# Spreading a pair's relation products over chunks 7 to 31 of the next pair

## The chip, the cores and the metric

The kernel runs on one core of a Trainium2 chip. The metric is the device time of one execution in microseconds. Engines: PE (TensorE, the matmuls), PEld (its weight loads), DVE (VectorE), ACT (ScalarE), POOL (GpSimd) and SP (SyncE).

## The reference, cut to what matters

A relational graph convolution with a residual. There are N = 6250 nodes with 128 features, E = 200000 edges sorted by destination, and R = 65 relations.

```python
seg = dst * R + edge_type
sums = segment_sum(x[src], seg, N * R).reshape(N, R, 128)
cnt = segment_sum(ones, seg, N * R).reshape(N, R, 1)
agg = sums / maximum(cnt, 1.0)
h = einsum('nri,rio->no', agg, W_rel) + x @ W_root + bias + x @ W_res + b_res
h = relu((h - mean(h)) * rsqrt(var(h) + EPS) * gamma + beta)     # over the nodes
out = layernorm(x + h)                                           # over the features
```

## The kernel before, in words

**Chunks, groups, pairs, tiles.** The 200000 edges are cut into 1563 chunks of 128. 16 chunks are a group, 32 chunks a pair (49 pairs, the last with 27 chunks), and 128 chunks a tile (13 tiles, the last with 27 chunks). Below, c is a chunk, p its pair, i = c % 32 its place in the pair, and k = c % 128 its place in the tile.

**One chunk.** POOL gathers the 128 source rows of the chunk from a table in HBM into one of 18 buffers xg (line 521, one indirect DMA per chunk; a row is 256 wide, the value split in a high and a low part). It may issue the gather of chunk c once PE has finished chunk c - 17, since a buffer is used for its own chunk and for the one after (line 520). DVE makes a one-hot matrix `onehot` of the edges' segments, scaled by 1/count (line 1003, in `one_hot`); it has 10 buffers, so it waits until PE has finished chunk c - 9. PE multiplies the two (`aggregate`, lines 626 and 632; line 632 is the carry of the chunk before, which the first chunk of a group lacks) into one of six PSUM banks ps. ACT copies the bank into the big buffer agg at a dynamic offset (line 759, `evacuate`).

**One pair.** agg has two halves; pair p fills one of them while PE works on the other. When the chunks of pair p - 1 are all copied out, PE multiplies each of the 65 relation matrices with that pair's sums (`transform`, line 656, 128x144, two instructions a product). These products are cut into pieces that stand behind the chunks' aggregations of pair p, in PE's own program order:

```python
aggregate(c)
if p >= 1 and i >= 2:
    n = pair_len(p) - 2
    lo, hi = R * (i - 2) // n, R * (i - 1) // n
    if hi > lo:
        transform(p - 1, lo, hi)
```

The first piece waits (lines 642 to 653) for the copies of pair p - 1, for DVE's additions of earlier groups (`h_add`) and, in some pairs, for what else uses the same PSUM bank. The last piece, behind chunk 31, releases `trans_ps`. DVE then adds the two groups of the pair to H (`add_group`, lines 1021 and 1026), at its own places i = 6 and 10 of the pair after. ACT's first copy of pair p + 1 waits for it too (line 758).

**The row work of a tile.** While tile t runs, the rows of tile t + 1 are prepared. DVE compares every edge's segment with those of its 64 neighbours in eight compares (`compare`, line 942, 1.28 to 1.75 us each, both inputs in SBUF), which stand behind its one-hots k = 76, 78, ... 90, with two buffers. PE sums each compare with four matmuls (`sum_matches`, line 556) behind its chunks k = 70, 72, ... 84, that is behind i = 6, 8, ... 20 of the tile's third pair. DVE's one-hot k = 76 + 2j, right ahead of compare j, needs PE to have finished chunk k = 67 + 2j, that is place i = 3 + 2j. Later PE turns the rows (`turn_rows` at k = 108, `turn_offsets` at k = 116).

**The end.** Behind the last chunk come a check value (line 707), a flag on which every engine branches (line 1089), the 65 products of the last pair, the last additions, batch statistics, and the rows' layernorm.

The change touches PE's loop in the block at lines 685 to 692 alone.

Of the kernel before, what the change touches and what calls it, by code (L numbers as in the profile page):

```python
# [27 lines left out]
LO_AHEAD = 4  # L28
UP = 6
CMAX = 12  # L30
PE_CMP = 70
DVE_READ = 36
DVE_SEG = 40
# [18 lines left out]
def gnn(nc, x, src, dst, et, w_rel, w_root, bias, w_res, b_res, gamma, beta, out):  # L52
    N, F = x.shape
    E = src.shape[0]
    R = w_rel.shape[0]
# [46 lines left out]
    def pair_len(p):  # L102
        return min(2 * GC, NCH - p * 2 * GC)
# [4 lines left out]
    with ExitStack() as ctx:  # L108
# [108 lines left out]
        assert UP == NPS and 4 * (NROOT - UP) + 3 <= 2 * GC  # L217
        CNT_PAIR = PE_CMP // (2 * GC)
        TURN_PAIR = PE_ROWS // (2 * GC)
        tally = tb[CNT_PAIR % 2]  # L220
        turn = tb[TURN_PAIR % 2]
        assert TC % (4 * GC) == 0 and SB % 8 == 0
        assert DVE_CMP > PE_CMP and DVE_CMP % (2 * GC) > 10 and DVE_SUM // (2 * GC) == CNT_PAIR
        assert PE_CMP + 2 * NCMP <= DVE_SUM and DVE_OFFS // (2 * GC) == TURN_PAIR and PE_ROWS % (2 * GC) > 10

# [315 lines left out]
        def _(pe):  # L541
            def sum_matches(t, j):
                q, h = j // 2, j % 2
                pe.wait_ge(cmp_rdy, t * NCMP + j + 1)
                if j == 0 and t == 0:
                    pe.wait_ge(identb_rdy, 1)
                if j == 0 and t >= 1:
                    pe.wait_ge(h_add, 2 * (pair_of_count(t) - 1))
                for g in range(h * SB // 8, (h + 1) * SB // 8):
                    for back in range(2):  # L550
                        step = EW - 1 if back else EW
                        at = HALO - 1 - q * SB if back else HALO
                        full = same[:]
                        rows = bass.AP(tensor=full.tensor, offset=full.offset + at + 4 * g * step,
                                       ap=[list(full.ap[0]), [step, 4], [1, P]])
                        ins = nc.tensor.matmul(tally[:].rearrange("p (k e) -> p k e", e=P), identb[:], rows,  # L556
                                               start=(j == 0 and g == 0 and back == 0),
                                               stop=(j == NCMP - 1 and g == SB // 4 - 1 and back == 1))
                ins.then_inc(cmp_used, 1)

            def turn_rows(t):
                pe.wait_ge(rows_rdy, t + 1)
                if t >= 1:
                    pe.wait_ge(offs_rdy, t)
                    pe.wait_ge(h_add, 2 * (pair_of_turn(t) - 1))
                nc.tensor.transpose(turn[:, 0:P], vrow[:], ident[:])
                nc.tensor.transpose(turn[:, P:2 * P], segr[:], ident[:])
                if t >= 1:
                    nc.tensor.transpose(turn[:, 2 * P:3 * P], srcf[:], ident[:])
                nc.tensor.matmul(turn[:, 3 * P:3 * P + 1], sel[:], tc(T_B), start=True, stop=True).then_inc(turn_ps, 1)  # L570
# [8 lines left out]
            def root_transpose(b):  # L579
                n = 4 if b < NROOT - 1 else 1  # L580
                if b == 0:
                    pe.wait_ge(x_in[0], 16)
                if b == NXT:
                    pe.wait_ge(x_in[1], 16)
                if b == UP:
                    pe.wait_ge(offs_rdy, 1)
                    for q in range(2, 5):
                        pe.wait_ge(x_in[q], 16)
                if NXT <= b < UP:
                    pe.wait_ge(root_xT, b - NXT + 1)  # L590
                if b > UP:
                    pe.wait_ge(root_xT, b)
                for k in range(n):
                    ins = nc.tensor.transpose(root_bank(b)[0][:, k * P:(k + 1) * P], xnat[:, 4 * b + k, :], ident[:])
                ins.then_inc(root_tr, 1)

            def root_product(b):
                n = 4 if b < NROOT - 1 else 1
                if b == 0:
                    pe.wait_ge(wsum_rdy, 1)  # L600
                if NXT <= b < UP:
                    pe.wait_ge(up_h, b - NXT + 1)
                if b > UP:
                    pe.wait_ge(root_h, b - UP)
                pe.wait_ge(root_xT, b + 1)
                nc.tensor.matmul(root_bank(b)[1][:, 0:n * P], wsum[:], root_x(b)[:, 0:n * P], start=True,
                                 stop=True).then_inc(root_ps, 1)

            def aggregate(c):
                o = c % NOH  # L610
                if c < RING:
                    pe.wait_ge(first_lo, c + 1)
                else:
                    pe.wait_ge(gath[c % RING], 16 * (c // RING + 1))
                pe.wait_ge(oh_rdy, c + 1)
                if c < NXT:
                    pe.wait_ge(root_xT, UP - NXT + c + 1)
                elif c < NPS:
                    pe.wait_ge(up_h, UP - NPS + c + 1)
                else:  # L620
                    pe.wait_ge(evac, c - NPS + 1)
                w = OW if last_of_group(c) else W6
                carried = c % GC > 0
                for part in range(2):
                    rows = rows_in_sbuf(c)[:, part * F:(part + 1) * F]
                    ins = nc.tensor.matmul(ps[c % NPS][:, 0:w], rows, onehot[o][:, 0:w], start=(part == 0),  # L626
                                           stop=(part == 1 and not carried))
                if carried:
                    o = (c - 1) % NOH
                    for part in range(2):  # L630
                        rows = rows_in_sbuf(c - 1)[:, part * F:(part + 1) * F]
                        ins = nc.tensor.matmul(ps[c % NPS][:, 0:R + 1], rows, onehot[o][:, W6:W6 + R + 1], start=False,  # L632
                                               stop=(part == 1))
                ins.then_inc(agg_ps, 1)
# [5 lines left out]
            def transform(p, lo, hi):  # L640
                if lo == 0:
                    pe.wait_ge(evac, min((p + 1) * 2 * GC, NCH))
                    if p == 0:
                        pe.wait_ge(w_in, 32)
                    if p == 1:
                        pe.wait_ge(root_h, NROOT - UP)
                    if p >= 2:
                        pe.wait_ge(h_add, 2 * (p - 1))
                    for t in range(1, NTL):
                        if p == pair_of_turn(t):  # L650
                            pe.wait_ge(offs_rdy, t + 1)
                        if p == pair_of_count(t):
                            pe.wait_ge(count_rdy, t + 1)
                o = tb[p % 2][:, 0:2 * WIN].rearrange("o (g n) -> o g n", g=2)
                for r in range(lo, hi):
                    ins = nc.tensor.matmul(o, wsb[:, r * F:(r + 1) * F], pair_rhs(p, r), start=(r == 0), stop=(r == R - 1))  # L656
                if hi == R:
                    ins.then_inc(trans_ps, 1)
# [26 lines left out]
            for c in range(NCH):  # L685
                p, i, t, k = c // (2 * GC), c % (2 * GC), c // TC, c % TC
                aggregate(c)
                if p >= 1 and i >= 2:
                    n = pair_len(p) - 2
                    lo, hi = R * (i - 2) // n, R * (i - 1) // n  # L690
                    if hi > lo:
                        transform(p - 1, lo, hi)
                if p == 0:
                    if i % 4 == 0 and UP + i // 4 < NROOT:
                        root_transpose(UP + i // 4)
                    if i % 4 == 2 and UP + i // 4 < NROOT:
                        root_product(UP + i // 4)
                if t + 1 < NTL:
                    if PE_CMP <= k < PE_CMP + 2 * NCMP and k % 2 == 0:
                        sum_matches(t + 1, (k - PE_CMP) // 2)  # L700
                    if k == PE_ROWS:
                        turn_rows(t + 1)
                    if k == PE_OFFS:
                        turn_offsets(t + 1)
# [29 lines left out]
            for b in range(NB):  # L734
# [6 lines left out]
                for t in range(BG):  # L741
                    i = b * BG + t
                    n = NLAST if i == NT - 1 else P
# [128 lines left out]
        def _(dve):  # L872
# [77 lines left out]
            def weights(t, low_at):  # L950
                dve.wait_ge(count_rdy, t + 1)
                add_at = step(nc.vector.tensor_scalar(rrow[:], ncnt[:], 1.0, None, ALU.add))
                over_at = step(nc.vector.tensor_scalar(wide[:], ncnt[:], float(CMAX - 1), None, ALU.is_gt))
                dve.wait_ge(dstep, add_at)
# [323 lines left out]
```

## Time and profile before

| | us |
|---|---|
| three runs, median (lowest to highest) | 2088.67 (2088.38 to 2092.3) |
| the profiled execution's own time | 2086.91 |
| its span, first to last instruction | 2084.9 |
| POOL's gathers of line 521, first and last start in the span | 45.5 and 2022.6 |
| PE busy; DVE; ACT; POOL | 1939.5; 1436.9; 1481.9; 1533.0 |
| PE idle ahead of line 626, of it until a gather landed | 103.6, 99.4 |
| mean granted TensorE clock | 0.994 |

How to read it: busy time is the union of an engine's instructions over the span. An instruction's idle time is that of its engine just before it, with what released it. Times in a timeline count from the span's start. A name such as `xg<-xtab,srcT` gives what an instruction writes and reads. In a timeline, neighbouring instructions of one line stand merged with their count, and each product of line 656 is two instructions, so x4 is two products and x6 three.

### The profile page before, as it was taken

To read this page: it belongs to the slowest core of one execution; us is meant where nothing else is said; L and a number is where in the kernel's file an instruction comes from. 1 tells how busy PE (TensorE), PEld (TensorE's weight loads), DVE (VectorE), ACT (ScalarE), POOL (GpSimd) and SP (SyncE) were. 2 spreads that over 40 slices of the span, in tenths; PEclk is the share of its full clock that TensorE was granted. 3 is DMA by queue.
4 is the path that set the end of the run, shared out by engine and by line. 5 is a ranking of instruction groups with operands and counts; after the bars stand their busy time and mean duration, and the time that the engine had idled before them with its cause. 6 is when DMAs were issued, how large, how long until landed. Compare 5 with 4: busy or idle time off the path is not lost.

```text
span 2084.9 us, 38051 instructions
## 1 busy us (share of the span) xinstructions
PE 1939.5 (93%) x13298; PEld 1799.8 (86%) x13298; DVE 1436.9 (69%) x2530; ACT 1481.9 (71%) x1651; POOL 1533.0 (74%) x1582
## 2 busy tenths in 40 slices
PE   5899999999999999999999999999999999999997
PEld 3899888888889888888988988888888988888987
DVE  7886686676676667667668667667667667667656
ACT  4878767767767767776776776776776776777773
POOL 5777777777777777777777777777777777777760
PEclk9999999999999999999999999999999999999999
DMA  8744544444544444454444444444454444444443
GB/s 278 206 101 107 111 100 106 111 99 107 112 98 104 108 105 101 107 113 99 107 111 99 107 111 96 106 112 99 107 111 101 105 107 102 103 106 104 102 107 109
DMA packets 244737, 233.85 MB, mean 112 GB/s; under 512 B 27097, under 2 KB 239491, under 8 KB 243907
## 3 DMA queue, kind: packets, MB, share of 16 engines
q0 software_dynamic: 223056, 203.79, 43.9%
q1 hardware_dynamic: 21491, 27.60, 4.3%
q8 instruction: 111, 1.82, 0.4%
q14 instruction: 79, 0.65, 0.1%
HBM read 218.48 MB, written 12.80 MB: 111 GB/s over the span
## 4 chain that ended last, share of the span: by engine, by line
PE 64%; DMA 21%; POOL 8%; issue 4%; DVE 1%; ACT 1%; SPq 0%; ACTq 0%; DVEq 0%; POOLq 0%
PE tb L656 29%; PE ps L626 23%; DMA xg<-xtab,srcT 20%; POOL xg L521 8%; PE ps L632 7%; PE tb L556 4%; ACT agg L759 1%; POOL wsb L511 1%; DMA wsb<-in_x_dram,srcT 0%; DVE lst L1192 0%; DMA eth<-in_edge_type_dram 0%; DVE agg L1216 0%; PE ps L733 0%; DVE onehot L1003 0%; PE ps L744 0%
## 5 line engine op out<-in xcount | busy, mean ns | idle before, releaser
L521 POOL DMA_INDIRECT xg<-xtab,srcT x1545 | 1506.1, 975 | 474.4 <-issue 231.9
L759 ACT ACTIVATE agg<-ps 128x390 f32 (+1 forms) x1563 | 1439.1, 924 | 542.2 <-PE ps L632 430.7
L1003 DVE TENSOR_SCALAR onehot<-iota,segT,vT 128x456 fp32r<-128x456 f32 x1563 | 1120.0, 742 | 362.2 <-PE ps L632 352.9
L656 PE MATMUL tb<-agg,wsb 128*128 128x144 f32 x6370 | 1133.2, 304 | 3.9 <-ACT agg L759 2.5
L626 PE MATMUL ps<-onehot,xg 128*128 128x390 f32 (+1 forms) x3126 | 978.9, 395 | 103.6 <-DMA xg<-xtab,srcT 99.4
L656 PEld LDWEIGHTS tb<-agg,wsb 128*128 128x128 f32 x6370 | 868.6, 191 | 4.0 <-ACT agg L759 2.6
L626 PEld LDWEIGHTS ps<-onehot,xg 128*128 128x128 f32 x3126 | 487.8, 189 | 199.3 <-DMA xg<-xtab,srcT 157.2
L632 PEld LDWEIGHTS ps<-onehot,xg 128*128 128x128 f32 x2930 | 540.9, 189 | 3.9
L632 PE MATMUL ps<-onehot,xg 128*128 128x66 f32 x2930 | 448.8, 235 | 0.0
L942 DVE SCALAR_TENSOR_TENSOR same<-rel 128x1088 bf16<-128x1088 f16 (+3 forms) x104 | 157.2, 1515 | 0.0
L1021 DVE SCALAR_TENSOR_TENSOR tmph<-iota,lastg,tb 128x72 f32<-128x72 f32 x98 | 27.9, 284 | 143.0 <-PE tb L656 140.9
L556 PE MATMUL tb<-same,identb 128*128 128x512 bf16 x416 | 108.5, 384 | 5.9 <-DVE same L942 5.9
L556 PEld LDWEIGHTS tb<-same,identb 128*128 128x128 bf16 x416 | 40.3, 98 | 37.3 <-DVE same L942 8.8
L969 DVE COPY vT<-tb 128x128 f32<-128x128 f32 x13 | 3.8, 291 | 45.3 <-PE tb L570 45.3
L987 DVE CAST offrow<-tb 1x128 int32<-1x128 f32 x13 | 3.6, 279 | 44.4 <-PE tb L576 44.4
L511 POOL DMA_INDIRECT wsb<-in_x_dram,srcT x18 | 22.7, 1260 | 15.3 <-DVE srcT L1039 10.1
L1026 DVE SCALAR_TENSOR_TENSOR H<-tmph,H 128x72 f32 x98 | 23.1, 236 | 13.2 <-DVE tmph L1021 0.5
L779 ACT ACTIVATE agg<-agg 128x1536 fp32r<-128x1536 f32 (+1 forms) x5 | 6.2, 1249 | 12.2 <-DMA agg<-in_x_dram 12.2
L744 PE MATMUL ps<-ident,H 128*128 128x128 f32 (+1 forms) x70 | 13.8, 279 | 0.4 <-issue 0.2
L840 ACT ACTIVATE cols<-cols 128x1 f32<-128x1 f32 x1 | 0.2, 203 | 18.9 <-DVE cols L1228 18.9
L745 PE MATMUL ps<-agg,ident 128*128 128x128 f32 (+1 forms) x70 | 13.5, 275 | 0.0
L955 DVE RECIPROCAL vrow<-rrow 128x128 f32<-128x128 f32 x13 | 12.3, 946 | 0.0
(131 smaller groups left out, 336.0 us busy)
## 6 DMA issues: line engine op xcount, KB each, us to landing
xg<-xtab,srcT POOLq DMA_INDIRECT x1545, 2.8
xtab<-agg SPq DMA_DIRECT2D x4, 1536.0 KB, 5.8
hinit<-H SPq DMA_DIRECT2D x1, 3125.0 KB, 10.6
agg<-in_x_dram SPq DMA_DIRECT2D x4, 768.0 KB, 7.4
out_dram<-agg SPq DMA_DIRECT2D x6, 448.0 KB, 3.0
dsth<-in_dst_dram SPq DMA_DIRECT2D x23, 64.0 KB
eth<-in_edge_type_dram SPq DMA_DIRECT2D x23, 64.0 KB
srcr<-in_src_dram SPq DMA_DIRECT2D x12, 64.0 KB
```

Source lines behind the costliest of these rows:

```text
L511: pool.indirect_dma_start(out=first_x[:, c, :], out_offset=None, in_=x, in_offset=bass.IndirectOffsetOnAxis(ap=srcT[0][:, c:c + 1], axis=0 ...
L521: pool.indirect_dma_start(out=xg[c % RING][:], out_offset=None, in_=xtab.bitcast(F32R), in_offset=bass.IndirectOffsetOnAxis(ap=srcT[t % 2] ...
L556: ins = nc.tensor.matmul(tally[:].rearrange("p (k e) -> p k e", e=P), identb[:], rows, start=(j == 0 and g == 0 and back == 0), stop=(j == ...
L626: ins = nc.tensor.matmul(ps[c % NPS][:, 0:w], rows, onehot[o][:, 0:w], start=(part == 0), stop=(part == 1 and not carried))
L632: ins = nc.tensor.matmul(ps[c % NPS][:, 0:R + 1], rows, onehot[o][:, W6:W6 + R + 1], start=False, stop=(part == 1))
L656: ins = nc.tensor.matmul(o, wsb[:, r * F:(r + 1) * F], pair_rhs(p, r), start=(r == 0), stop=(r == R - 1))
L744: nc.tensor.matmul(rows_ps(b, t)[0:n, :], H[:, i * P:i * P + n], ident[:], start=True, stop=False)
L759: nc.scalar.activation(agg_group(g)[:, bass.ds(off, n), :], ps[c % NPS][:, 0:n * R].rearrange("f (n r) -> f n r", r=R), ACT.Copy).then_inc ...
L942: nc.vector.scalar_tensor_tensor(out=o, in0=here, scalar=1.0, in1=shifted(lo + j * n + 1, n, EW - lo), op0=ALU.mult, op1=ALU.is_equal).the ...
L1003: nc.vector.tensor_scalar(onehot[o][:].rearrange("p (a b) -> p a b", a=3), iota3[:, :, 0:IW], segT[t % 2][:, k:k + 1], vT[t % 2][:, k:k + ...
L1021: nc.vector.scalar_tensor_tensor(out=tmph[:, s, :], in0=iota3[:, 0, 0:WIN], scalar=lastg[:, g:g + 1], in1=tb[p % 2][:, s * WIN:(s + 1) * W ...
L1026: nc.vector.scalar_tensor_tensor(out=h, in0=tmph[:, s, :], scalar=1.0 / SCALE, in1=h, op0=ALU.mult, op1=ALU.add).then_inc(h_add, 1)
```

## The change: what it does

A constant TFIRST = 7 takes the place of the 2, and the divisor follows it.

```diff
+TFIRST = 7
...
             for c in range(NCH):
                 p, i, t, k = c // (2 * GC), c % (2 * GC), c // TC, c % TC
                 aggregate(c)
-                if p >= 1 and i >= 2:
-                    n = pair_len(p) - 2
-                    lo, hi = R * (i - 2) // n, R * (i - 1) // n
+                if p >= 1 and i >= TFIRST:
+                    n = pair_len(p) - TFIRST
+                    lo, hi = R * (i - TFIRST) // n, R * (i - TFIRST + 1) // n
                     if hi > lo:
                         transform(p - 1, lo, hi)
```

The 65 products of a full pair stand behind 25 chunks (two or three behind each) where they stood behind 30 (two, and three behind every sixth or so). In the last pair, of 27 chunks, they stand behind 20 chunks (three, and four behind every fourth) where they stood behind 25. No other engine's program changes.

## Rows read from the trace of the kernel before

**Rows 1.** The page, busy time, share of the span and instructions of each engine.

```profile
PE 1939.5 (93%) x13298; PEld 1799.8 (86%) x13298; DVE 1436.9 (69%) x2530; ACT 1481.9 (71%) x1651; POOL 1533.0 (74%) x1582
```

**Rows 2.** The page's groups: count | busy us, mean ns | idle before.

```profile
L521 POOL DMA_INDIRECT xg<-xtab,srcT x1545 | 1506.1, 975 | 474.4 <-issue 231.9
...
L626 PE MATMUL ps<-onehot,xg 128*128 128x390 f32 (+1 forms) x3126 | 978.9, 395 | 103.6 <-DMA xg<-xtab,srcT 99.4
...
L942 DVE SCALAR_TENSOR_TENSOR same<-rel 128x1088 bf16<-128x1088 f16 (+3 forms) x104 | 157.2, 1515 | 0.0
```

**Rows 3.** View of line 521: ns shortest/median/longest, first and last start.

```profile
L521 POOL DMA_INDIRECT xg<-xtab,srcT x1545: 937/941/2223, 45.5 to 2022.6; - x194
```

**Rows 4.** Timeline of PE: start us, us; pair 47, chunks 25 to 27.

```profile
1985.05 0.62 PE L626 MATMUL ps<-onehot,xg 128*128 128x390 f32 x2
...
1986.38 0.62 PE L626 MATMUL ps<-onehot,xg 128*128 128x390 f32 x2
...
1987.46 0.61 PE L626 MATMUL ps<-onehot,xg 128*128 128x390 f32 x2
```

**Rows 5.** The same view, pair 2, chunks 1 and 2.

```profile
116.84 0.31 PE L632 MATMUL ps<-onehot,xg 128*128 128x66 f32 x2
...
117.42 0.30 PE L632 MATMUL ps<-onehot,xg 128*128 128x66 f32 x2
```

**Rows 6.** The same view, pair 48, chunks 1 and 2.

```profile
1994.18 0.62 PE L626 MATMUL ps<-onehot,xg 128*128 128x390 f32 x2 [0.47 <-DMA xg<-xtab,srcT]
...
1995.45 0.63 PE L626 MATMUL ps<-onehot,xg 128*128 128x390 f32 x2 [0.50 <-DMA xg<-xtab,srcT]
```

**Rows 7.** Timeline of DVE, the seventh and eighth compare of one burst.

```profile
950.28 0.75 DVE L1003 TENSOR_SCALAR onehot<-iota,segT,vT 128x456 fp32r<-128x456 f32 x1 [0.37 <-PE ps L632]
950.95 1.68 DVE L942 SCALAR_TENSOR_TENSOR same<-rel 128x1472 bf16<-128x1472 f16 x1
...
953.86 1.75 DVE L942 SCALAR_TENSOR_TENSOR same<-rel 128x1536 bf16<-128x1536 f16 x1
```

**Rows 8.** Timeline of POOL, the same stretch.

```profile
951.61 1.83 POOL L521 DMA_INDIRECT xg<-xtab,srcT  x1 [0.30 <-issue]
953.74 0.94 POOL L521 DMA_INDIRECT xg<-xtab,srcT  x1 [0.30 <-issue]
954.99 1.43 POOL L521 DMA_INDIRECT xg<-xtab,srcT  x1 [0.30 <-issue]
```

**Rows 9.** Timeline of PE, the same stretch, chunks 15 and 17 of the pair.

```profile
949.33 0.77 PE L626 MATMUL ps<-onehot,xg 128*128 128x456 f32 x2
...
952.17 0.70 PE L626 MATMUL ps<-onehot,xg 128*128 128x390 f32 x2
```

**Rows 10.** The view of line 942 over three bursts: usual, shortest later one, longest.

```profile
L942 DVE SCALAR_TENSOR_TENSOR same<-rel x8: 1277/1516/1748, 933.5 to 953.9; 128x1088 bf16<-128x1088 f16 x1, 128x1152 bf16<-128x1152 f16 x1, 128x1216 bf16<-128x1216 f16 x1, 128x1280 bf16<-128x1280 f16 x1
...
L942 DVE SCALAR_TENSOR_TENSOR same<-rel x8: 1282/1514/1749, 1753.5 to 1773.2; 128x1088 bf16<-128x1088 f16 x1, 128x1152 bf16<-128x1152 f16 x1, 128x1216 bf16<-128x1216 f16 x1, 128x1280 bf16<-128x1280 f16 x1
...
L942 DVE SCALAR_TENSOR_TENSOR same<-rel x8: 1282/1514/1746, 768.8 to 790.9; 128x1088 bf16<-128x1088 f16 x1, 128x1152 bf16<-128x1152 f16 x1, 128x1216 bf16<-128x1216 f16 x1, 128x1280 bf16<-128x1280 f16 x1
```

**Rows 11.** Windows of PE: stretch, us, PE busy, granted clock, DMA share, GB/s.

```profile
1011.02:1014.43 3.41, 1.18 (x8) 1.00 0.47 102
1014.44:1017.84 3.40, 3.40 (x13) 0.50 0.50 115
...
772.10:775.50 3.40, 1.94 (x13) 1.00 0.41 89
```

**Rows 12.** Timeline of PE, last pair: chunks 7, 26, last products.

```profile
2003.11 0.61 PE L626 MATMUL ps<-onehot,xg 128*128 128x390 f32 x2
...
2026.18 0.67 PE L626 MATMUL ps<-onehot,xg 128*128 128x456 f32 x2
...
2029.27 16.16 PE L656 MATMUL tb<-agg,wsb 128*128 128x144 f32 x130 [1.34 <-issue]
```

## The prediction

> **What bounds the kernel now.** I read the page's busy times first: PE is busy for 93% of the span, POOL for 74% [rows 1], which points to PE. The groups correct this. PE stood idle 103.6 us ahead of line 626, 99.4 of it until a gather had landed, while each of POOL's 1545 gathers took 975 ns after 474.4 / 1545 = 0.31 us of idle time [rows 2]. The view of line 521 settles it: the shortest gather is 937 ns, the median 941, and the stream runs from 45.5 to 2022.6 us [rows 3]. A gather and its gap make 1.25 us. 1545 of these are 1925 us; the stream takes 1977. So POOL works back to back, never held by its ring of buffers, and the kernel's time is the lead-in of 45.5, the stream, and the tail of 2084.9 - 2022.6 = 62.3 us.
>
> PE keeps step. In the timeline the start of one chunk to the next is 1.33 us with three products behind it and 1.08 with two, so a product is 0.25 [rows 4]. A chunk with none costs 0.58 when its rows are there [rows 5] and 1.27 when PE waits for them [rows 6].
>
> What stretches the stream beyond 1925 us is mostly DVE's compare: 104 of them, 157.2 us [rows 2]. In the pair of timelines, a gather that starts while a compare runs (951.61 and 954.99; the compares run from 950.95 and from 953.86) takes 1.83 and 1.43 us and ends 0.81 us behind the compare's end; the one that starts 0.12 us ahead of a compare (953.74) takes 0.94 [rows 7, 8]. So each compare resets POOL's rhythm. From one compare to the next POOL fits two gathers, and they take the compares' spacing: about 2.49 us is free, what the spacing has beyond that is stretch. A burst of eight lasts 20.4 us from first to last start, and in the later tiles 19.7 to 22.1 [rows 10].
>
> **The change, part by part.** It adds and removes no instruction; it moves PE's products past PE's own aggregations. No DMA, no SP or POOL instruction moves. Every wait inside `transform` now stands five chunks later, so it is met sooner; I cost it at nothing. The first five chunks after a pair's first two lose two or three products each, the other 25 have 2.6 in place of 2.17.
>
> An ordinary pair: the first seven chunks run at the gathers' pace, 1.25, and the rest cost PE 0.58 + 2.6 x 0.25 = 1.23, still below 1.25. PE ends the pair where it ended it, and `trans_ps` is released behind chunk 31 as before. Cost: 0. Its cover is POOL's stream; if that were gone, the light chunks' idle time (7 x 0.67 = 4.7 us a pair) would be the price. The cover inside the heavy stretch is thin, 0.02 us a chunk, so what is late there stays late until the next light chunks.
>
> The pair with the compares (12 times; the first burst of the 13 comes before the stream): DVE's compare j is held by PE's chunk i = 3 + 2j. The first is set by DVE's own work behind `trans_ps`, unmoved. Chunks 3 to 7 are at the gathers' pace in both kernels. The seventh hangs on chunk 15: PE has shed the two products behind chunk 6, and behind chunks 7 to 14 it has 20 in place of 18, so it arrives as before. The eighth hangs on chunk 17. Behind chunks 15 and 16 stood two and two products and now stand three and three. PE's spacing from chunk 15 to 17 was 949.33 to 952.17, 2.84 us [rows 9], and becomes 2.84 + 2 x 0.25 = 3.34. DVE's own spacing, from 950.95 to 953.86, was 2.91 [rows 7] and hid it; now PE's shows. The burst grows by 3.34 - 2.91 = 0.43 us, POOL's last stretched gather by as much, and 12 bursts give 5.2 us. The bounds: the bursts could all shrink to the shortest row (19.7 for 20.4: 12 x 0.7 = 8.4 us less), as when PE enters them with a backlog of gathered rows and rushes the light chunks, or grow to the longest (22.1: 20 us more) [rows 10]. I take the value from the usual burst, since most are like it.
>
> Here a rule is to be weighed. By the rows, a compare stretches a gather and is not stretched itself: the one at 953.86 began 0.12 us into a gather and took its 1.75 [rows 7, 8]. The Trainium skill, SBUF - State Buffer, section on who interferes with whom, has DVE instructions with two SBUF inputs and a GpSimd instruction that reads SBUF share an interface, on which whoever comes first holds off the other for its whole length. By that page the compare would wait for a gather already begun, the stretch would not follow the spacing, and the 5.2 us would be nought. The rows speak for a hold at a gather's start alone, and the sum goes by them.
>
> The clock. After a stretch in which PE was busy 1.18 of 3.41 us, the granted clock fell to 0.50, the 1.2 GHz level, from 1014.44 to 1017.84; after one with 1.94 of 3.40 it stayed at 1.00 [rows 11]. The light chunks now keep PE busy for 0.6 of each 1.25 us for some nine us in every pair, a share between these two. So I expect a fall in most pairs. At half speed a light chunk needs about 1.0 to 1.2 us, still under the gathers' 1.25, so a fall inside the light chunks costs nothing. One that reaches the products costs up to half of 3.4 = 1.7 us; in an ordinary pair that is a backlog that the next light chunks take back, in a compare pair it can lengthen the burst. Against it stands that a backlog carried into a burst shortens it. I take the two as cancelling, and leave 0 to 1.7 us per burst for the range.
>
> The tail. In the last pair, chunks 7 to 26 took 2026.18 - 2003.11 = 23.07 us with 49 products between, where 19 gathers need 23.7; after the change 61 stand there, and a chunk costs PE 0.58 + 3.25 x 0.25 = 1.39, over the gathers' 1.25. Twelve products more are 3.0 us; the three that stood behind chunk 6 are gone from in front, 0.75 less; behind chunk 26 are four for three, 0.25 more. Nothing hides this: the check, the flag and the 16.16 us of last products stand behind it [rows 12]. Together 2.5, between 0 (if PE made it up) and 4.2 (with a clock fall).
>
> The sum: 5.2 + 2.5 = 7.7 us. The profiled execution's span goes from 2084.9 to 2092.6 and its own time from 2086.91 to 2094.6. That execution was 1.8 us below the median of the runs shown; from the median, 2088.67, it is 2096.4.
>
> **The rivals.** *Only the tail counts.* The bursts keep their length, since something else than chunk 17 holds the eighth compare, or since its gather is stretched by the compare's length alone. For it: seven of the eight compares don't move. It gives 2088.67 + 2.5 = 2091.2.
>
> *The change does nothing to the time.* POOL bounds it and PE makes up the last pair behind its gathers; against it are the 1.39 us a chunk. 2088.7.
>
> *Faster: bursts shortened.* PE enters the compare pairs with a backlog of more than about 1 us, since the heavy stretch no longer takes backlog away; it then rushes the light chunks, and DVE's own 2.5 to 2.9 us set the whole burst. That gives 2088.67 - 8.4 + 2.5 = 2082.8. It decides where the backlog at a compare pair's first chunk is above 1 us as a rule.
>
> *Slower by the clock.* The fall reaches the products in most pairs. With the middle of its price in 12 bursts and the tail that is 13 x 0.85 = 11 us on top: 2107. For PE to become the bound it would have to lose more than the 99.4 us of waits, 2.0 us in each of 49 pairs, over the 1.7 that one fall can cost; two falls a pair would give 49 x 3.4 - 99.4 = 67 us, 2156. The Trainium skill, TensorE: Matmul & The Clock Gate, section on HAM oscillation, has a kernel whose groups of matmuls stand apart by waits on DMA throttled anew at each of them; by that rule this rival is the rule of the case.
>
> **How the numbers follow.** The forecast has 0.48, only the tail 0.20, nothing 0.08, shortened bursts 0.07, the clock in bursts 0.14 and PE as the bound 0.03. The range, 2089 to 2105, leaves out the faster case, PE as the bound and the upper part of the clock's. A change of 0.2%, 4.2 us, is about what a measurement here can tell from none. Faster: 0.07. Within: the tail alone and nothing, 0.28. Slower: the rest, 0.65.
>
> **What would show it.** In the changed profile POOL's idle time per gather should still be 0.31, the stream's first start 45.5, and its end some 5 us later; the eighth compare should start about 3.3 us behind the seventh; PE's waits for gathers should stand at i = 1 to 7, with the clock at 0.50 there in many pairs; the last pair's chunk 26, which started 3.6 us behind the last gather's start, should start about 6 us behind it. The forecast is wrong if POOL idles longer than 0.31 (its ring holds it, PE is the bound), if the bursts' lengths don't change, or if the last chunk comes at once behind its gather.

## The result, and the profile after

The kernel before runs in a median of 2088.67 us (8 runs, 2083.4 to 2092.3), the changed one in 2101.01 (8 runs, 2098.32 to 2103.8). The ratio is 1.0058, 95% interval [1.0045, 1.0071]: slower by some 12 us. The profiled execution of the changed kernel is one of its quicker ones, 2094.91 us of its own time, span 2092.1; a second profile, of the run `full_again` below, has 2103.98 and 2101.5. Where a size is read below, both stand.

The page of the kernel after: busy line and groups, as in [rows 1, 2].

```profile
PE 1953.8 (93%) x13298; PEld 1857.6 (89%) x13298; DVE 1432.1 (68%) x2530; ACT 1484.3 (71%) x1651; POOL 1537.5 (73%) x1582
...
L522 POOL DMA_INDIRECT xg<-xtab,srcT x1545 | 1510.6, 978 | 474.0 <-issue 288.9
...
L627 PE MATMUL ps<-onehot,xg 128*128 128x390 f32 (+1 forms) x3126 | 1000.2, 405 | 91.6 <-DMA xg<-xtab,srcT 88.4
...
L943 DVE SCALAR_TENSOR_TENSOR same<-rel 128x1088 bf16<-128x1088 f16 (+3 forms) x104 | 157.2, 1515 | 0.0
```

The view of line 522 (before: 521), as in [rows 3]: ns shortest/median/longest, first and last start.

```profile
L522 POOL DMA_INDIRECT xg<-xtab,srcT x1545: 936/938/1999, 45.4 to 2026.5; - x194
```

POOL's idle time is 474.0 / 1545 = 0.31 us a gather as before [rows 2], so its ring of buffers does not hold it and PE has not become the bound: PE's waits for gathers are 88.4 us, they were 99.4. The stream runs from 45.4 to 2026.5, 1981.2 us (before 1977.0), and the tail behind the last gather's start is 65.6 (before 62.3). The median gather was 938 ns in this execution, 941 in the one before and in the second profile of the changed kernel; taken over the gathers under 960 ns the mean moved by 2.2 ns, 3.4 us in 1545 of them, and that goes with the execution, not with the change. A better measure of the stretch is therefore the sum over all gathers of what each took above the median of its execution, good to 1 or 2 us: 52.2 us before, 61.4 after, 66.4 in the second profile. With the tails (3.3 and 3.0) that makes 12.5 and 17.2 us more; by the times it is 12, with an interval of 9.4 to 14.8.

PE's aggregations (line 627) take longer at the same count: 395 ns became 405 [rows 2], and the page's mean granted clock is 0.952 where it was 0.994. Between the first and the last gather's start 188 us ran at 0.50 (the 1.2 GHz level), before 17 us.

The timeline of DVE in the fourth of the twelve bursts, kernel after (start us, us), compares three to five, seven and eight:

```profile
611.61 1.42 DVE L943 SCALAR_TENSOR_TENSOR same<-rel 128x1216 bf16<-128x1216 f16 x1
...
614.34 1.48 DVE L943 SCALAR_TENSOR_TENSOR same<-rel 128x1280 bf16<-128x1280 f16 x1
...
617.58 1.55 DVE L943 SCALAR_TENSOR_TENSOR same<-rel 128x1344 bf16<-128x1344 f16 x1
...
624.13 1.68 DVE L943 SCALAR_TENSOR_TENSOR same<-rel 128x1472 bf16<-128x1472 f16 x1
...
627.40 1.75 DVE L943 SCALAR_TENSOR_TENSOR same<-rel 128x1536 bf16<-128x1536 f16 x1
```

The seventh to the eighth is now 627.40 - 624.13 = 3.27, before 2.91 [rows 7]: the forecast said "about 3.3". And the timeline of POOL beside the eighth:

```profile
626.93 0.94 POOL L522 DMA_INDIRECT xg<-xtab,srcT  x1 [0.31 <-PE ps L633]
628.17 1.79 POOL L522 DMA_INDIRECT xg<-xtab,srcT  x1 [0.30 <-issue]
```

The gather that starts ahead of the compare takes 0.94, the one that starts inside it 1.79, and it ends at 629.96, 0.81 behind the compare's end at 629.15, as in [rows 7, 8]. So it is throughout: in this profile 96 gathers start inside a compare of the twelve bursts and every one ends 0.81 to 0.83 us behind that compare's end, while 94 of the 96 compares start inside a gather and take what they take otherwise (the first compare of a burst 1.28 us, inside a gather in ten bursts and outside in two). This burst lasts 627.40 - 606.52 = 20.88 us; five of the twelve do (20.9).

The same view in the second burst, compares three to five:

```profile
283.53 1.42 DVE L943 SCALAR_TENSOR_TENSOR same<-rel 128x1216 bf16<-128x1216 f16 x1
...
288.07 1.48 DVE L943 SCALAR_TENSOR_TENSOR same<-rel 128x1280 bf16<-128x1280 f16 x1
...
291.33 1.55 DVE L943 SCALAR_TENSOR_TENSOR same<-rel 128x1344 bf16<-128x1344 f16 x1
```

From the third to the fourth compare it takes 288.07 - 283.53 = 4.54 us where the burst above took 2.73. The windows of PE (us, busy, granted clock, DMA share, GB/s) and PE's timeline ahead of it show why:

```profile
268.60:278.83 10.23, 8.69 (x59) 1.00 0.50 112
278.83:285.66 6.83, 6.10 (x24) 0.50 0.44 99
285.66:304.00 18.34, 18.34 (x124) 1.00 0.36 80
```

```profile
276.99 0.62 PE L627 MATMUL ps<-onehot,xg 128*128 128x390 f32 x2 [0.54 <-DMA xg<-xtab,srcT]
...
278.24 0.62 PE L627 MATMUL ps<-onehot,xg 128*128 128x390 f32 x2 [0.48 <-DMA xg<-xtab,srcT]
...
279.78 1.89 PE L557 MATMUL tb<-same,identb 128*128 128x512 bf16 x4 [0.73 <-DVE same L943]
```

PE went through the light chunks at the gathers' pace, busy some 0.8 us of each 1.25, never idle for more than 0.54 at a time ahead of the fall (each time for a gather's rows), and the clock was at 0.50 from 278.83 to 285.66. The sums of the first compare, at 279.78, took 1.89 us, and the first chunks with products ran at half speed too. So the compare that hangs on chunk 9 came 1.8 us later than in the burst above, where the fall was over after 3.41 us, at 609.92. None of the twelve bursts is without a fall: it begins within 1.7 us of the first compare and lasts 3.41 us in seven (20.9 to 21.6) and 6.83 in five (22.3 to 22.9). In the kernel before no burst has one. The mean of the twelve is 21.73, before 20.50. Not all of that length is stretch: in the 4.54 us POOL fitted three gathers, 3.73 us with their gaps, where it fits two in the 2.73.

The tail, PE's timeline for chunks 7 and 26 and the last products, and POOL's last gather:

```profile
2005.73 0.83 PE L627 MATMUL ps<-onehot,xg 128*128 128x390 f32 x2 [0.43 <-DMA xg<-xtab,srcT]
...
2033.17 0.67 PE L627 MATMUL ps<-onehot,xg 128*128 128x456 f32 x2
...
2036.50 16.16 PE L657 MATMUL tb<-agg,wsb 128*128 128x144 f32 x130 [1.34 <-issue]
```

```profile
2026.54 0.94 POOL L522 DMA_INDIRECT xg<-xtab,srcT  x1 [0.30 <-issue]
```

Chunks 7 to 26 took 27.44 us, before 23.07 [rows 12]. Chunk 26 starts 6.63 behind the last gather's start (forecast about 6), before 3.6; the last products take 16.16 as before. The clock was at 0.50 from 2005.97 to 2009.39, inside this stretch.

### The profile page after: what moved, and what is told of

Read it like the earlier page. It is cut to its first block, busy times and chain, and to the rows that moved or that the text cites. A ratio compares the mean times of both kernels' runs of the same rounds, so it can differ in the third digit from the quotient of the medians.

```text
span 2092.1 us, 38051 instructions
## 1 busy us (share of the span) xinstructions
PE 1953.8 (93%) x13298; PEld 1857.6 (89%) x13298; DVE 1432.1 (68%) x2530; ACT 1484.3 (71%) x1651; POOL 1537.5 (73%) x1582
## 4 chain that ended last, share of the span: by engine, by line
PE 69%; DMA 12%; POOL 10%; issue 4%; DVE 3%; ACT 1%; DVEq 0%; SPq 0%; ACTq 0%; POOLq 0%
PE tb L657 34%; PE ps L627 21%; DMA xg<-xtab,srcT 11%; POOL xg L522 9%; PE ps L633 7%; PE tb L557 4%; DVE onehot L1004 1%; ACT agg L760 1%; POOL wsb L512 1%; DVE same L943 0%; DMA wsb<-in_x_dram,srcT 0%; DVE lst L1193 0%; DMA eth<-in_edge_type_dram 0%; DVE agg L1217 0%; DVEq L340 0%
## 5 line engine op out<-in xcount | busy, mean ns | idle before, releaser
L522 POOL DMA_INDIRECT xg<-xtab,srcT x1545 | 1510.6, 978 | 474.0 <-issue 288.9
L657 PE MATMUL tb<-agg,wsb 128*128 128x144 f32 x6370 | 1102.5, 306 | 1.3 <-issue 1.3
L627 PE MATMUL ps<-onehot,xg 128*128 128x390 f32 (+1 forms) x3126 | 1000.2, 405 | 91.6 <-DMA xg<-xtab,srcT 88.4
L657 PEld LDWEIGHTS tb<-agg,wsb 128*128 128x128 f32 x6370 | 880.9, 195 | 1.4 <-issue 1.4
L627 PEld LDWEIGHTS ps<-onehot,xg 128*128 128x128 f32 x3126 | 512.9, 197 | 139.1 <-DMA xg<-xtab,srcT 114.5
L633 PEld LDWEIGHTS ps<-onehot,xg 128*128 128x128 f32 x2930 | 564.3, 197 | 4.0
L633 PE MATMUL ps<-onehot,xg 128*128 128x66 f32 x2930 | 461.9, 240 | 0.0
L557 PE MATMUL tb<-same,identb 128*128 128x512 bf16 x416 | 118.7, 412 | 13.9 <-DVE same L943 13.8
```

Source lines behind the costliest of these rows:

```text
L522: pool.indirect_dma_start(out=xg[c % RING][:], out_offset=None, in_=xtab.bitcast(F32R), in_offset=bass.IndirectOffsetOnAxis(ap=srcT[t % 2] ...
```

## The experiments

Each ratio is to the kernel before, timed beside it on the same chip. "Bursts" is the mean length from first to last compare over the twelve in the stream, "excess" the sum of the gathers' time above their median, "tail" the time behind the last gather's start, all three from one profiled execution each; "clock" is the mean granted clock of its span.

| kernel | ratio [95%] | bursts | excess | tail | clock |
|---|---|---|---|---|---|
| before | 1 | 20.50 | 52.2 | 62.3 | 0.994 |
| after | 1.0058 [1.0045, 1.0071] | 21.73 | 61.4 | 65.6 | 0.952 |
| full_again | 1.0057 [1.0045, 1.0069] | 22.28 | 66.4 | 65.3 | 0.946 |
| last_pair_only | 1.0020 [1.0009, 1.0030] | 20.64 | 55.3 | 65.5 | 0.994 |
| compare_pairs_only | 1.0078 [1.0066, 1.0090] | 22.57 | 72.0 | 62.6 | 0.980 |
| other_pairs_only | 0.9915 [0.9901, 0.9928] | 19.07 | 38.2 | 62.4 | 0.953 |
| kept_busy | 1.0011 [1.0002, 1.0020] | 20.65 | 54.7 | 64.8 | 0.993 |
| kept_busy_again | 1.0005 [0.9995, 1.0015] | 20.62 | 52.4 | 64.7 | 0.994 |
| kept_busy_two_behind_15 | 0.9988 [0.9978, 0.9997] | 20.15 | 52.4 | 64.5 | 0.996 |
| other_pairs_kept_busy | 0.9949 [0.9931, 0.9967] | 19.73 | 48.6 | 62.5 | 0.997 |
| compare_pairs_kept_busy | 1.0000 [0.9989, 1.0012] | 21.11 | 57.5 | 62.7 | 0.995 |
| late_in_compare_pairs | 0.9963 [0.9951, 0.9976] | 19.75 | 46.0 | 62.8 | 0.978 |
| early_last_pair | 0.9932 [0.9919, 0.9945] | 19.17 | 36.8 | 66.7 | 0.953 |
| short_compare | 0.9778 [0.9764, 0.9792] | 20.23 | 5.8 | 65.0 | 0.962 |

**The change taken apart by pairs.** `full_again` is the changed kernel as it is. The three others make it in one kind of pair each, by one line in place of TFIRST:

```diff
+first = TFIRST if p == NPAIR - 1 else 2                  # last_pair_only
+first = TFIRST if p % 4 == 2 else 2                      # compare_pairs_only
+first = 2 if p % 4 == 2 or p == NPAIR - 1 else TFIRST    # other_pairs_only
```

> The changed kernel once more, for a second look at its trace. Compares theory: the burst of eight compares lasts about 21.7 us from first to last start where it lasted 20.5, and about half of the twelve bursts are lengthened to over 22 by a fall of the clock; the tail behind the last gather's start is 65.5 us for 62.3; the whole is 10 to 14 us over the kernel before. Rival, a chance of the first profile: bursts near 20.9 throughout and a whole of 7 to 8 us over.

> Only the last pair starts its products at chunk 7. Tail theory: POOL's stream is as before, the tail behind the last gather's start is 65 to 66 us for 62.3, the whole 2.5 to 3.5 us over the kernel before, a ratio of 1.0012 to 1.0017. Rival, all of the loss is in the bursts: a ratio of 1.000.

> Only the twelve pairs in which DVE compares start their products at chunk 7. Forecast's theory, the eighth compare alone is late: bursts of 20.9 us, 5 us over the kernel before, ratio 1.0025. Clock theory, the fall in the light chunks reaches the products too: some bursts of over 22 us, 8 to 10 us over, ratio 1.004 to 1.005. Tail as before, 62.3.

> Every pair but the compare pairs and the last starts its products at chunk 7. Both theories: bursts 20.5 us on the mean, tail 62.3, POOL's stream as before and the time too, ratio 0.999 to 1.001, although the clock falls in most of these 35 pairs. Rival, PE's lost time itself reaches the stream: a ratio of 1.002 or more, with POOL idle for over 0.31 us a gather.

`last_pair_only` moves the tail alone, by 65.5 - 62.3 = 3.2 us; its ratio's interval, 1.9 to 6.3 us, holds that. `compare_pairs_only` is slower than the whole change, and than both of its theories had it. Its third burst, DVE, compares two to four:

```profile
444.79 1.35 DVE L944 SCALAR_TENSOR_TENSOR same<-rel 128x1152 bf16<-128x1152 f16 x1
...
448.40 1.42 DVE L944 SCALAR_TENSOR_TENSOR same<-rel 128x1216 bf16<-128x1216 f16 x1
...
452.62 1.48 DVE L944 SCALAR_TENSOR_TENSOR same<-rel 128x1280 bf16<-128x1280 f16 x1
```

Here the second to third compare took 3.61 us and the third to fourth 4.22, while the trace has the clock at 0.50 from 442.77 to 449.6. Nine of the twelve bursts have a second or third spacing of over 3.3 us.

`other_pairs_only` beats both kernels, the one before by 0.85%, where both theories expected nothing. DVE, its second burst, compares three, four, seven and eight, and the view of its gathers:

```profile
282.43 1.42 DVE L944 SCALAR_TENSOR_TENSOR same<-rel 128x1216 bf16<-128x1216 f16 x1
...
285.07 1.48 DVE L944 SCALAR_TENSOR_TENSOR same<-rel 128x1280 bf16<-128x1280 f16 x1
...
293.49 1.68 DVE L944 SCALAR_TENSOR_TENSOR same<-rel 128x1472 bf16<-128x1472 f16 x1
...
296.41 1.75 DVE L944 SCALAR_TENSOR_TENSOR same<-rel 128x1536 bf16<-128x1536 f16 x1
```

```profile
L522 POOL DMA_INDIRECT xg<-xtab,srcT x1545: 936/937/1979, 45.2 to 2002.9; - x194
```

The seventh to the eighth is 2.92, and all seven spacings, 2.51 to 2.93, are DVE's own; each of the twelve bursts lasts 19.1 us. The rows of a compare pair's chunk 0 had landed 1.6 to 4.1 us before PE started it (0.1 to 1.3 before the change), in the first of the twelve 9.5. Here and below the landing is put at the median 2.77 us behind the gather's start. This is the backlog of the "faster" rival, with the compare pairs' own products left where they were. The stream is 1957.7 us. The clock is at 0.50 for nearly as long as in the whole change (181 us for 188), but never in a burst: the falls lie in the ordinary pairs. PE comes to the compare pair at full clock with landed rows ahead of it, and its products keep it there. The parts do not add: -0.85 + 0.78 + 0.20 is 0.13%, the whole is 0.57. Beside the compare pairs' and the last pair's part (0.98% together, if they add) the ordinary pairs' part still saves 0.4%, some 8 us of the 18 that it saves alone.

**The clock held.** Two products of the identity, written to the bank that the chunk's own aggregation then overwrites, so that the output is unchanged, stand in front of each of chunks 0 to 6 of a pair.

```diff
+if c >= 2 * GC and c % (2 * GC) < TFIRST:
+    pe.wait_ge(evac, c - NPS + 1)
+    for _ in range(2):
+        nc.tensor.matmul(ps[c % NPS][:, 0:P], ident[:], ident[:], start=True, stop=True)
```

> The changed kernel with two matmuls of ident by ident in front of each of chunks 0 to 6 of pairs 1 to 48, into the PSUM bank that the aggregation then overwrites, so that PE is busy for about 1.05 of each 1.25 us there; the output is unchanged. Clock theory (falls in the light chunks lengthen the bursts of the compare pairs): granted clock 0.99, no burst over 21.5 us, mean 20.9, and the time 3 to 6 us under the changed kernel, ratio to the kernel before about 1.003 to 1.004. Rival (the products' pace alone lengthens them): bursts of 21.7 to 22.3 on the mean as in the changed kernel, ratio 1.0057.

> The kept-busy kernel once more, for comparison on the same chip: ratio 1.000 to 1.002, bursts 20.3 to 20.7 us on the mean, tail 64.8 us.

The page of kept_busy, then DVE's compares six to eight of its second burst:

```profile
L522 POOL DMA_INDIRECT xg<-xtab,srcT x1545 | 1503.9, 973 | 474.5 <-issue 302.0
...
L631 PE MATMUL ps<-onehot,xg 128*128 128x390 f32 (+1 forms) x3126 | 976.1, 394 | 36.7 <-DMA xg<-xtab,srcT 34.6
```

```profile
291.64 1.61 DVE L947 SCALAR_TENSOR_TENSOR same<-rel 128x1408 bf16<-128x1408 f16 x1
...
294.95 1.68 DVE L947 SCALAR_TENSOR_TENSOR same<-rel 128x1472 bf16<-128x1472 f16 x1
...
298.22 1.75 DVE L947 SCALAR_TENSOR_TENSOR same<-rel 128x1536 bf16<-128x1536 f16 x1
```

Line 631's mean is 394 ns again and the clock 0.993; the time at 0.50 between the first and the last gather's start is 16 us (before 17). The seventh to eighth compare still takes 3.27, so the change's own cost in a burst stands, but 10 to 11 us of the 12 are gone, where 3 to 6 were expected. Bursts of 19.9 stand beside such of 20.7. The ordinary pairs' backlog reaches the compare pair (1.4 to 3.3 us at chunk 0 from the second of the twelve on), carries the burst to the fourth or fifth compare at DVE's own spacing, and then is used up.

`kept_busy` leaves the price of the placement, and `kept_busy_two_behind_15` undoes the part of it that the forecast named: behind chunks 15 and 16 of a compare pair stand two products each in place of the changed kernel's three and three; the others shift among the neighbours.

```diff
+done = [R * j // n for j in range(n + 1)]
+if p % 4 == 2:
+    done[9:13] = [22, 24, 27, 30]
+lo, hi = done[i - TFIRST], done[i - TFIRST + 1]
```

> The changed kernel kept busy as before, and in the compare pairs two products instead of three behind chunks 15 and 16, the missing ones behind 17 to 19. If the eighth compare hangs on chunk 17: its distance from the seventh 2.92 us for 3.27, all bursts 0.35 us shorter, 4 us in all, ratio to the kernel before 0.998 to 1.000 where kept_busy has 1.001. Rival, something else holds it: no difference from kept_busy_again.

DVE, the same three compares of the same burst:

```profile
291.08 1.61 DVE L950 SCALAR_TENSOR_TENSOR same<-rel 128x1408 bf16<-128x1408 f16 x1
...
294.39 1.68 DVE L950 SCALAR_TENSOR_TENSOR same<-rel 128x1472 bf16<-128x1472 f16 x1
...
297.30 1.75 DVE L950 SCALAR_TENSOR_TENSOR same<-rel 128x1536 bf16<-128x1536 f16 x1
```

2.91 in place of 3.27, in all twelve bursts. The gather that starts inside the eighth compare is 0.50 us over the median where it was 0.85; over the twelve bursts that is 5.9 us for 10.2, so 4.3 us. From 2087.07 for kept_busy_again to 2083.59 it is 3.5 us between the medians (4.3 by 12 x 0.36): the mechanism of chunk 17 is there, and near the 5.2 of the forecast. The size rests on these two, not on the excess of the whole stream, which is 52.4 in both profiles: outside the bursts the gathers have 7.5 us there against 4.5.

The same guard put on one kind of pair only (the condition takes p % 4 == 2, or its opposite, and the products stand as in compare_pairs_only or other_pairs_only):

> Only the compare pairs start their products at chunk 7, and two matmuls of ident by ident stand in front of their chunks 0 to 6, so that the clock does not fall; the output is unchanged. This is the forecast's first term by itself, without backlog and without falls. If the forecast's working was right, bursts of 20.9 us for 20.5, 5 us over the kernel before, ratio 1.002 to 1.003, against 15.6 us over (1.0078) with the falls. Rival, the falls are not what costs: 1.007 or more again.

> The kernel that starts at chunk 7 in the ordinary pairs alone, with the same two matmuls in front of their chunks 0 to 6. Theory 1, the backlog of 2 to 5 us with which PE enters the compare pairs, and that shortens their bursts to 19.07, comes from clock falls that reach the products: without falls the backlog is 1 us, the bursts 20.5 us and the time that of the kernel before, ratio 0.999 to 1.001. Theory 2, it comes from the products' pace of 1.23 us a chunk, which takes no backlog away: bursts 19.1 to 19.5, ratio 0.992 to 0.994.

With the clock held, the compare pairs' part falls from 1.0078 to 1.0000, below what was expected, though the excess in its profile is 5.3 us above before. The interval reaches to +2.5 us, so part of that difference is left open. The ordinary pairs' part, on the other hand, gets worse, 0.9949 for 0.9915, between its two theories: the backlog at the compare pairs' chunk 0 is smaller (1.0 to 1.5 us), and the bursts are 19.73. PE in the ordinary pair ahead of the second burst shows why, first other_pairs_only (a window as above, then chunks 7 and 8), then other_pairs_kept_busy (the same chunks):

```profile
236.43:243.26 6.83, 5.88 (x23) 0.50 0.70 161
...
239.39 1.02 PE L627 MATMUL ps<-onehot,xg 128*128 128x390 f32 x2 [0.31 <-DMA xg<-xtab,srcT]
...
241.42 1.03 PE L627 MATMUL ps<-onehot,xg 128*128 128x390 f32 x2
```

```profile
239.64 0.60 PE L631 MATMUL ps<-onehot,xg 128*128 128x390 f32 x2
...
240.69 0.61 PE L631 MATMUL ps<-onehot,xg 128*128 128x390 f32 x2
```

At 0.50 chunk 7 with its two products takes 2.03 us, at full clock 1.05. In all eleven ordinary pairs that stand right ahead of a compare pair (from the second burst on) such a fall lies at chunk 7. PE is there 0.5 us behind the landings at chunk 6 and 2.9 behind at chunk 11, on the mean, and of these the heavy stretch sheds 0.6 up to chunk 31. With the clock held it is 0.9 at chunk 6, 0.8 at chunk 11 and 1.1 at chunk 31. The backlog at the compare pair's chunk 0 is 0.7 us on the mean before the change, 2.5 in other_pairs_only and 1.3 with the clock held, so about half of it is what the clock falls leave late: a fall ahead of the compare pair's products costs, one ahead of an ordinary pair's products helps the burst that comes next.

**Products behind the burst.** In compare pairs from chunk 18 on, `first = 18 if p % 4 == 2 else 2`; all others as in the kernel before.

> The kernel before with the compare pairs' products behind chunks 18 to 31 and all others as before. Theory (a burst is as long as PE's pace over chunks 3 to 17 makes it, down to DVE's own 19.07, and POOL's stream is stretched by what it is longer): all bursts 19.07 us, the sum of what gathers take over 0.94 us falls by 16 us, ratio 0.991 to 0.993, with no need of a backlog. Rival (what helped was PE's backlog or the lower clock in the ordinary pairs): bursts 20.5, ratio 1.000.

DVE, its third burst, compares two to five:

```profile
440.88 1.35 DVE L944 SCALAR_TENSOR_TENSOR same<-rel 128x1152 bf16<-128x1152 f16 x1
...
444.52 1.41 DVE L944 SCALAR_TENSOR_TENSOR same<-rel 128x1216 bf16<-128x1216 f16 x1
...
447.55 1.48 DVE L944 SCALAR_TENSOR_TENSOR same<-rel 128x1280 bf16<-128x1280 f16 x1
...
450.26 1.55 DVE L944 SCALAR_TENSOR_TENSOR same<-rel 128x1344 bf16<-128x1344 f16 x1
```

It is faster than before, 0.9963, but less than expected. With no products at all in the first 18 chunks the clock falls in each of these pairs (from 439.11 for 6.83 us here), and the second and third spacing are 3.64 and 3.03 where DVE needs 2.58 and 2.65. The last ones are near DVE's own.

**The last pair earlier.** other_pairs_only, with the last pair's products behind chunks 2 to 20 so that PE is through when the last rows land.

```diff
+n = 19 if p == NPAIR - 1 else pair_len(p) - first
+if p >= 1 and first <= i < first + n:
```

> A version meant to beat both: chunk 7 in the ordinary pairs, chunk 2 in the compare pairs, and the last pair's products behind chunks 2 to 20 of its 27. Theory: bursts 19.07, and behind the last gather's start a tail of 60.5 to 61 us for 62.3; ratio 0.990 to 0.991.

A miss: the tail is 66.7 us in place of 60.5 to 61, and 0.9932 is above the 0.9915 of other_pairs_only. PE's timeline at the end and the window of PE:

```profile
2003.15 0.61 PE L627 MATMUL ps<-onehot,xg 128*128 128x390 f32 x2
...
2006.80 0.19 PE L709 MATMUL tb<-ones,cols 128*1 128x1 f32 x2
2010.47 19.12 PE L657 MATMUL tb<-agg,wsb 128*128 128x144 f32 x130 [3.48 <-ACT agg L761]
```

```profile
2009.66:2016.49 6.83, 6.02 (x25) 0.50 1.03 287
```

PE is done with the last chunk at 2006.9, but ACT's copies of 1.1 us a chunk lag behind chunks rushed in 0.58, so the last products start at 2010.47 after 3.48 us of waiting for ACT. In that wait the clock fell, and they took 19.12 for 16.16. What PE saved came back as a wait and as half speed.

**What a compare costs.** short_compare leaves out seven of the eight rows of each compare of tiles 1 to 12, so that those counts are left out of the result; all waits and positions stay as in the changed kernel.

```diff
+if t >= 1:
+    o = o[:, 0:1, :]
+    here = rel[:, lo:EW].rearrange("p (a e) -> p a e", a=1).to_broadcast([P, 1, EW - lo])
+    n = 1
```

> The changed kernel with each compare of tiles 1 to 12 cut to one of its eight rows of 136 to 192 columns (the counts, and so the output, leave out the other seven; PE sums them as before). If a running compare holds back a gather that starts in it, and nothing else of the burst does: gathers in the bursts take 0.94 us or little over, the sum of what gathers take over 0.94 falls from about 61 to 66 us to about 10 to 15, and the time falls by 45 to 55 us, ratio 0.978 to 0.984, although PE's pace is the same. Rival, PE's pace or the clock holds POOL by its ring: the time falls by less than 20 us.

```profile
L522 POOL DMA_INDIRECT xg<-xtab,srcT x1545 | 1455.0, 942 | 474.9 <-issue 297.4
...
L947 DVE SCALAR_TENSOR_TENSOR same<-rel 128x136 bf16<-128x136 f16 (+7 forms) x104 | 42.7, 414 | 0.0
```

The bursts are hardly shorter (20.23), the excess is 5.8 us (10 to 15 expected) instead of 61.4, and the stream 1926.4 us for 1981.2. That shows that running compares stretch the stream, and nothing else does by more than some 6 us: the 1925 us of the first paragraph of the prediction, measured. It shows too that the spacing does it only together with the length. While a compare lasts 1.3 to 1.75 us, a gather starts inside it and ends 0.81 us behind it, and as a rule two gathers take up the whole spacing; compares of 0.41 us leave the gathers alone in bursts of nearly the same length.

## Why the prediction was right, and where its sizes were off

The forecast was 2096.4 us, slower by 7.7; measured are 2101.0, slower by 12. The side and the bound were right, the clock's term, put at nothing on balance, was too small.

*POOL bounds it, and its ring does not hold.* Right: 0.31 us a gather and a first start of 44.8 to 45.5, in every kernel above.

*The eighth compare.* Right: 3.27 for the forecast 3.34, against 2.91, and undoing it alone gives 3.5 to 4.3 us (forecast term 5.2). "Seven of the eight compares don't move" was wrong in detail. In the bursts of 20.9 us the fourth to fifth and fifth to sixth compare take 3.25 (before 3.01), since two and three products stand there for two and two, and the third to fourth takes 2.74 for 3.04, since the products ahead are gone. Together the shorter bursts are 20.9 for the usual 20.4 [rows 10], +0.5 where the forecast had +0.43, but that near hit is partly luck, since a short clock fall lies in each of them.

*The ordinary pair costs nothing.* Right, and more than right: by itself this part gains 18 us. PE shows a backlog of landed rows at the next pair's start. The heavy stretch hardly sheds it (0.03 us a chunk), which is what the forecast's "what is late there stays late" said, and it is built up at the clock falls at chunk 7 (PE is 0.5 us behind the landings at chunk 6, 2.4 at chunk 11), which the forecast's clock paragraph named as a backlog and did not price. The "faster" rival needed it above 1 us; it was (1.5 to 2.6 in eleven bursts). But its second half did not follow. In the compare pair's own light chunks PE uses the backlog up (it waits for landings at chunks 5 and 6 in the rows above), the clock falls there, and from the fourth compare on PE's 3.25 sets the spacing.

*The clock fall and the backlog, "I take the two as cancelling".* This is the step that failed. They don't: holding the clock takes 10 to 11 us off, and with it the change is at 1.0005 to 1.0011. The fall comes in every burst of the changed kernel, at the first compare, and in five of twelve it reaches far into the chunks with products. The rival "slower by the clock" priced it at 0.85 us in each of 13 places, 11 us on top of 7.7; the measured total lies between the forecast and that rival, and inside the range. That the total came out near has luck in it: a clock term that was missed and a backlog that was not counted work against each other. With the clock held the compare pairs' part is 1.0000 without the ordinary pairs' backlog, and the whole change, tail included, 1.0005 to 1.0011 with it, so how much the backlog paid of the placement's price is not shown.

That the clock would fall was foreseen on a wrong reading. The forecast took a light chunk as 0.6 us busy of 1.25 and set that share between the two of [rows 11]. But in [rows 6] PE waits 0.47 and 0.50 us of 1.27, so it is busy for 0.8, and ahead of the fall at 278.83 it was busy 2.12 of 3.43 us (from 275.40 on), more than the 1.94 of 3.40 after which the clock had stayed at 1.00 [rows 11]. By these shares nothing spoke for a fall, and it came in every compare pair: that step was right by luck.

The Trainium skill, TensorE: Matmul & The Clock Gate, section on HAM oscillation, was the rule behind that rival. The trace agrees with its direction, 188 us at half clock for 17. The page puts the throttling down to waits on DMA between groups of matmuls. The trace has such waits ahead of the fall too, but in the rows above none was longer than 0.54 us.

*The tail.* Right in kind: forecast 2.5 us, measured 3.0 to 3.3 in three profiles, and 2.2 to 2.5 in the three with the clock held in all pairs. In the changed kernel's profile a clock fall of 3.4 us lies in it, and chunks 7 to 26 took 4.4 us more in place of 3.

*The hold between DVE and POOL.* The Trainium skill, SBUF - State Buffer, section on who interferes with whom, would have a compare wait for a gather already begun. The rows do not show it: the compare at 627.40 started 0.47 us into the gather at 626.93 and took its 1.75, that gather its 0.94. The measurement decides, as the forecast took it.

Not settled: why two executions of one kernel differ by some us beyond the gathers' median (in part the first compare's place against the gathers, by which its own gather is stretched by nought to 1.1 us), and the difference of some 5 us between ratio and profile of compare_pairs_kept_busy.

## What to carry to other kernels

An engine off the critical path can still pace the one on it: here PE paces DVE's compares, and these, as long as each catches a gather, stretch POOL's gathers by what their spacing has beyond two of them, so a move of PE's work is worth what it does to that spacing. Before work is moved to leave an engine light, look at what it does next: here the clock fell in or behind the light chunks, and the dense work right behind them ran at half speed. Whether that costs depends on who waits for that work: it cost in the compare pairs, and in the others it left a backlog that the next burst gained from. And take a change apart by the places where it acts; this one is -0.85% in one kind of pair and +0.78% in another, and made only where it helps it gives the best kernel of those with the whole output, 0.9915.

## What the runs showed of the hardware that was not expected

Falls of the granted clock in the stream lasted 3.41, 6.83 or 10.24 us, nothing between, and those at the bursts of the changed kernel came with PE still busy for some 0.8 of each 1.25 us. Fourteen products of the identity in each pair (0.28 us an instruction, two of these a product) removed nearly all of them, and the changed kernel's stream was 6 to 8 us shorter with them.

One landing that is late can do the same. In kept_busy's only long burst, PE's timeline has

```profile
1586.95 0.74 PE L661 MATMUL tb<-agg,wsb 128*128 128x144 f32 x4
1589.70 0.84 PE L631 MATMUL ps<-onehot,xg 128*128 128x390 f32 x2 [2.01 <-DMA xg<-xtab,srcT]
...
1592.20 1.61 PE L557 MATMUL tb<-same,identb 128*128 128x512 bf16 x4
```

a wait of 2.01 us for one gather's rows, and then the clock at 0.50 from 1589.94 for 3.41 us: together they made a spacing of 5.68 for 2.65. kept_busy_again has one such burst too, in another tile. What delayed the landing was not found.

The gathers' own time moved between executions, in every stretch of the stream alike: the medians are 938 and 941 ns, the means of those under 960 ns 938.5 and 940.7. That is 3.4 us over 1545 gathers, more than a quarter of the effect studied here, and a reason to compare what gathers take above their usual time and not spans.
